# A graph network's indirect transfers: two open at a time instead of eight

## The chip, the cores and the metric

The kernel runs on one core of a Trainium2 chip. Its metric is the time of one launch on the device in microseconds. A core has engines that run side by side and meet only at semaphores: TensorE (PE, with PEld for its weight loads), VectorE (DVE), ScalarE (ACT), GpSimd (POOL) and SyncE (SP), which mostly issues transfers. The transfers themselves run on 16 DMA engines that all queues share. A name with a q behind it (POOLq, SPq) is that engine's instruction queue: waits, branches, drains and issued transfers.

## The reference, cut to what matters

Four graph networks follow one another on 50,000 nodes of 128 features and 25,000 edges sorted by destination. Each is added to its input and normalized. The first is a graph attention network of four layers with self loops; only this one and what prepares it is touched by the change.

```python
def _gat_layer(x, src, dst, ea, W, We, a_s, a_d, a_e, b, g, beta):
    h = x @ W
    e = ea @ We
    alpha = h @ a_s
    alpha = alpha[src] + (h @ a_d)[dst] + e @ a_e
    alpha = jax.nn.leaky_relu(alpha, NEG_SLOPE)
    alpha = _segment_softmax(alpha, dst, N)
    out = jax.ops.segment_sum(h[src] * alpha[:, None], dst, num_segments=N) + b
    ...
for l in range(L):
    x = _gat_layer(x, src_f, dst_f, ea_f, W[l], We[l], ...)
```

The relational network, the SAGE network and the tensor product network behind it gather rows by `src` in the same way, each with its own code.

## The kernel before

**Two kinds of rows.** Most nodes receive no edge and have only their self loop, so a layer of attention is a plain product and a norm for them. These rows are worked through densely, in 98 blocks of 512 rows (`NBLK`). Nodes with incoming edges are worked through by edge slots: 25,088 slots, 196 columns (`K`) of 128, in 49 blocks of four columns (`KG`). A run of slots with one destination is summed by a scan.

**Stages.** Each stage is a `Pass` (`with Pass(...)`): five instruction streams, one for an engine, and at its end a drain on each and a barrier of all engines (lines 75 to 78). GpSimd leaves a stage that issued indirect transfers with a drain of its queue. The stages that matter here, in order:

- The map stage `dense0` (pass `x`): 98 blocks of `x @ W` into the table `gat_rows`, loads and stores issued by SyncE. Beside them GpSimd scatters the node map: 196 indirect transfers (line 858) of 128 pieces of 16 bytes each.
- The first attention stage (pass `p0`): `PlainLayers` runs three dense layers over all 98 blocks. GpSimd first gathers 196 columns by destination into four slots at the end of `H` (line 2308, a ring of its own that SyncE's stores free), and then, in `gather_rows` (line 2271), the 196 columns of rows by source into `H`. Each lands in a place of its own, 128 rows of 544 bytes. VectorE and TensorE end the stage with a short chain of steps for the logits (`Logits`), which waits for the columns by destination only.
- `soft0` and `d0`: the softmax of the layer and its 49 slot blocks, without GpSimd. They read all of `H`.
- Then for layers 1 to 3 again a stage (`p1` to `p3`), in which `gather_rows` fills `H` anew, 196 columns of 528 bytes a row, while `Plain` runs 32 or 33 dense blocks of everything behind the attention network, and after it `soft` and `d` of the layer.
- The stages of the other networks, with rings of their own.

**The ring.** An indirect transfer increments a semaphore by 16 when it has landed. Both loops use `RING` semaphores in turn, and transfer c waits first until transfer c - `RING` has landed on the same semaphore, so at most `RING` are open. The buffers don't ask for it: source and destination of each are its own. At the loop's end GpSimd waits for all semaphores. The waits stand in GpSimd's queue, in which nothing else stands during these loops, so only later transfers of the same loop and the end of the stage are behind them. In `gather_rows`:

```python
if c >= RING:
    pool.wait_ge(got[c % RING], c // RING * 16)
pool.indirect_dma_start(kn.H[:, c, 0:width], None, table, ...).then_inc(got[c % RING], 16)
...
for j in range(RING):
    pool.wait_ge(got[j], len(range(j, K, RING)) * 16)
```

Of the kernel before, what the change touches and what calls it, by code (L numbers as in the profile page):

```python
# [27 lines left out]
R_DST, R_SRC, R_TYPE, R_SH, R_LEN, R_TE = 0, 1, 2, 4, 8, 24  # L28
MUL = 32
PEEL = 10  # L30
RING = 8
EW = 320


# [124 lines left out]
class Kernel:  # L159
# [653 lines left out]
    def dense0(self):  # L813

        a, K, NP, NBLK, ident = self.a, self.K, self.NP, self.NBLK, self.ident
        with Pass(self.nc, "x") as q:
# [6 lines left out]
            pM = [q.ps(f"M{j}", 2) for j in range(2)]  # L823
            xin, stored, xstored, placed = q.sems("rows_in", 4), q.sems("stored", 4), q.sems("x_stored", 4), q.sems("map_placed", RING)
            tr, tk, mm_, om, xm, ir = (q.sem(n) for n in ("turned", "turned_kept", "product_made", "result_ready", "x_ready", "index_ready"))
# [25 lines left out]
            def _(pool):  # L851
# [3 lines left out]
                for c in range(K):  # L855
                    if c >= RING:
                        pool.wait_ge(placed[c % RING], c // RING * 16)
                    pool.indirect_dma_start(pieces, bass.IndirectOffsetOnAxis(mput[:, c:c + 1], 0), self.mapv[:, c // KT, c % KT, :], None,  # L858
                                            bounds_check=bound, oob_is_err=False).then_inc(placed[c % RING], 16)
                for j in range(RING):  # L860
                    pool.wait_ge(placed[j], len(range(j, K, RING)) * 16)

# [2089 lines left out]
```

## Time and profile before

| | before |
|---|---|
| median of 3 runs | 6419.53 us (6415.68 to 6423.09) |
| the profiled execution | 6426.87 us, span 6425.0 us |
| PE busy | 4428.1 us, 69% |
| DVE busy | 3971.1 us, 62% |
| ACT busy | 3099.2 us, 48% |
| POOL busy | 2879.2 us, 45% |
| GpSimd's queue of transfers (q0) | 90944 packets, 180.06 MB, 11.3% of the DMA engines' time |
| SyncE's queue of transfers (q1) | 943252 packets, 915.90 MB, 44.5% |

Since the stages follow one another, these shares are means over stages with different limits. What a stage costs is told by the engine that comes last to its barrier. A POOL group's busy time is the time in which GpSimd writes the descriptors of a transfer, not the time until the data has landed. The idle time behind it is the time before an instruction of the group, with what ended it: "issue" where the profile shows nothing that was waited for.

### The profile page before, as it was taken

Reading aid. Unit: us, or ns where it says so; the run is one execution under the profiler, and the core shown is the slowest. Engines: PE = TensorE matmul, PEld = TensorE weight load, DVE = VectorE, ACT = ScalarE, POOL = GpSimd, SP = SyncE. Lnnn points to the kernel's source line nnn. Section 1 sums busy time; section 2 is a strip of 40 time slices with the busy share of each in tenths; the row PEclk is TensorE's granted clock in tenths of the full one; section 3 lists DMA queues with packets and bytes.
Section 4 is the critical chain, followed back from the end, with each engine's and each line's share of the span. In section 5 each row is a group of like instructions: output and inputs, shape, how many; then the busy total and the mean of one; then the engine's idle time right before and its main releaser. Section 6 shows DMA issues by size and latency. Waiting matters only on the chain. (4 is left out here: it accounts for less than half of the span.)

```text
span 6425.0 us, 104120 instructions
## 1 busy us (share of the span) xinstructions
PE 4428.1 (69%) x24047; PEld 3647.7 (57%) x24047; DVE 3971.1 (62%) x11854; ACT 3099.2 (48%) x9921; POOL 2879.2 (45%) x2760
## 2 busy tenths in 40 slices
PE   4356678967976996697447977767756666775443
PEld 4345567855765775576435755546644444665443
DVE  0243578988968887897665456767743343445555
ACT  1011367877967896796442144547732122332111
POOL 0065357705701730470000076766556564334777
PEclk9977799988988998898555566767766566667555
DMA  9477899846845864684334434555467454443333
GB/s 78 89 191 210 254 322 320 276 143 195 261 144 158 248 215 148 185 264 166 95 98 125 137 122 141 177 167 166 167 184 212 151 172 138 130 129 129 112 121 102
DMA packets 1084590, 1098.87 MB, mean 171 GB/s; under 512 B 281033, under 2 KB 743931, under 8 KB 1083428
## 3 DMA queue, kind: packets, MB, share of 16 engines
q1 hardware_dynamic: 943252, 915.90, 44.5%
q0 software_dynamic: 90944, 180.06, 11.3%
q10 hardware_dynamic: 50196, 0.80, 2.0%
q8 instruction: 60, 0.98, 0.1%
q14 instruction: 138, 1.13, 0.1%
HBM read 528.86 MB, written 571.06 MB: 171 GB/s over the span
## 5 line engine op out<-in xcount | busy, mean ns | idle before, releaser
L2271 POOL DMA_INDIRECT H<-gat_rows,src_i x784 | 797.5, 1017 | 1072.4 <-POOLq L78 620.2
L1887 POOL DMA_INDIRECT s_G<-sage_rows,src_i x588 | 593.5, 1009 | 559.9 <-PE s_t L1897 266.4
L1669 POOL DMA_INDIRECT r_G<-rel_rows,idx x392 | 443.4, 1131 | 226.1 <-issue 110.6
L1903 PE MATMUL s_o<-s_hT,Ws 128*128 128x512 f32 x294 | 274.9, 1034 | 335.3 <-DVE s_sT L2004 335.3
L1581 DVE TENSOR_TENSOR_SCAN s_agT<-same_run,s_agT,s_t 128x512 f32<-128x512 f32 (+1 forms) x144 | 184.3, 1280 | 369.8 <-PE s_t L1897 363.1
L1189 PE MATMUL d_S<-ones,d_sqT 128*128 128x1 f32 x1568 | 247.7, 279 | 219.6 <-DVE d_ve L1264 219.6
L1189 PEld LDWEIGHTS d_S<-ones,d_sqT 128*128 128x128 f32 x1568 | 238.8, 233 | 259.4 <-issue 203.9
L1669 POOL DMA_INDIRECT r_G<-n_rows,src_i x196 | 213.6, 1090 | 339.4 <-POOLq L78 279.9
L2450 PE MATMUL p_M<-Wg,p_hT 128*128 128x132 f32 x2352 | 345.8, 293 | 21.1 <-DVE p_res L2507 13.6
L1680 PE MATMUL r_t<-r_oh,relv 8*128 8x512 f32 x294 | 227.3, 862 | 171.9 <-issue 71.8
L2507 DVE SCALAR_TENSOR_TENSOR p_res<-p_M,p_rr,cg 128x132 f32<-128x132 f32 x1176 | 334.4, 347 | 13.8 <-PE p_M L2450 12.8
L2450 PEld LDWEIGHTS p_M<-Wg,p_hT 128*128 128x128 f32 x2352 | 307.2, 201 | 51.0 <-issue 41.7
L1581 DVE TENSOR_TENSOR_SCAN r_agT<-same_run,r_agT,r_mT 128x512 f32<-128x512 f32 (+1 forms) x144 | 184.6, 1282 | 227.5 <-ACT r_mT L1714 226.4
L2116 PE MATMUL tp_w<-Wo,tp_agT 128*128 128x129 f32 x784 | 175.2, 413 | 189.9 <-DVE tp_v L2181 189.9
L2308 POOL DMA_INDIRECT H<-gat_rows,dst_i x196 | 195.5, 998 | 237.8 <-POOLq L78 124.0
L2091 POOL DMA_INDIRECT tp_G<-features,src_i x196 | 240.5, 1227 | 127.9 <-POOLq L78 68.4
L1682 PEld LDWEIGHTS r_t<-ident,r_G 128*128 128x128 f32 x1176 | 203.7, 261 | 161.0 <-issue 161.0
L2130 ACT ACTIVATE tp_junk<-tp_v 128x128 f32<-128x128 f32 x196 | 58.1, 297 | 462.5 <-DVE tp_v L2181 462.5
L2116 PEld LDWEIGHTS tp_w<-Wo,tp_agT 128*128 128x128 f32 x784 | 163.5, 317 | 202.8 <-DVE tp_v L2181 102.3
L1903 PEld LDWEIGHTS s_o<-s_hT,Ws 128*128 128x128 f32 x294 | 65.6, 278 | 373.9 <-DVE s_sT L2004 314.2
L858 POOL DMA_INDIRECT gat_rows<-mapv,x_mput x196 | 197.4, 1007 | 167.0 <-issue 167.0
L1213 ACT ACTIVATE d_hs<-d_hs,pl 128x128 f32<-128x128 f32 x784 | 248.4, 398 | 48.6 <-DMA d_hs<-gat_rows 36.8
(450 smaller groups left out, 13865.4 us busy)
## 6 DMA issues: line engine op xcount, KB each, us to landing
gat_rows<-p_res SPq DMA_DIRECT2D x294, 264.0 KB
sage_rows<-p_pl_s SPq DMA_DIRECT2D x294, 256.0 KB
gat_rows<-d_res SPq DMA_DIRECT2D x147, 264.0 KB
d_hs<-gat_rows SPq DMA_DIRECT2D x147, 256.0 KB
s_hT<-sage_slots_t SPq DMA_DIRECT2D x147, 256.0 KB
edge_weights<-mlp_U SPq DMA_DIRECT2D x49, 640.0 KB
tp_U<-edge_weights SPq DMA_DIRECT2D x49, 640.0 KB
gat_rows<-x_x SPq DMA_DIRECT2D x98, 272.0 KB
```

Source lines behind the costliest of these rows:

```text
L1189: mm = pe.matmul(pS[:, k:k + 1], sqT[:, b.s2, k * P:(k + 1) * P], self.ones[:, :], start=True, stop=True)
L1213: last = act.activation(hs[:, b.s4, k, :], hs[:, b.s4, k, :], ACT.Copy, scale=self.pl[:, bass.ds(b.n * KT + k, 1)])
L1581: return v.tensor_tensor_scan(out, kn.same[:, bass.ds(b.n * BLOCK, BLOCK)], rows, 0.0 if first else before, ALU.mult, ALU.add)
L1669: pool.indirect_dma_start(self.G[:, g % 4, k, :], None, table, bass.IndirectOffsetOnAxis(index[:, c:c + 1], 0), bounds_check=bound, oob_is ...
L1680: pe.matmul(pt[:, :], kn.relv[:, l, :], self.oh[:, b.s4, :], start=True, stop=False)
L1887: pool.indirect_dma_start(self.G[:, g % 4, k, :], None, kn.st[self.l], bass.IndirectOffsetOnAxis(kn.idx[:, c:c + 1], 0), bounds_check=boun ...
L1903: pe.matmul(self.po[:, :], kn.Ws[:, l, :], self.hT[:, b.s4, :], start=True, stop=True).then_inc(self.ownm, 1)
L2091: pool.indirect_dma_start(self.G[:, g % 4, k, :], None, kn.f, bass.IndirectOffsetOnAxis(kn.idx[:, c:c + 1], 0), bounds_check=bound, oob_is ...
L2116: mm = pe.matmul(self.pw[b.s2][:, k // 2, (k % 2) * (D + 1):(k % 2 + 1) * (D + 1)], self.agT[:, b.s2, h, k * P:(k + 1) * P], kn.Wo[:, h, : ...
L2271: pool.indirect_dma_start(kn.H[:, c, 0:width], None, table, bass.IndirectOffsetOnAxis(index[:, c:c + 1], 0), bounds_check=bound, oob_is_er ...
L2450: mm = pe.matmul(self.pM[self.bank(b, j)][:, k // 2, (k % 2) * TW:(k % 2 + 1) * TW], self.hT[l][:, b.s2, k * P:(k + 1) * P], kn.Wg[:, l, : ...
L2507: last = v.scalar_tensor_tensor(self.res[l][:, b.s4, k, :], self.pM[self.bank(b, j)][:, k // 2, (k % 2) * TW:(k % 2 + 1) * TW], self.rr[l] ...
```

## The change

The constant `RING` goes from 8 to 2. It is used in two places: the scatters of the node map in `dense0`, where it also sets the number of semaphores, and `gather_rows`, which the four attention stages call (`FirstRows` and `Rows`), again with as many semaphores. The gathers by destination (line 2308) and those of the other networks have rings of their own and stay. No work instruction is added, taken out or moved on any engine, and no data move differs. The wait ahead of transfer c is now for transfer c - 2, and at the end of each loop two semaphores are waited for instead of eight.

```diff
 MUL = 32
 PEEL = 10
-RING = 8
+RING = 2
 EW = 320
```

## Rows read from the trace of the kernel before

**Rows 1.** Stretches: us, busy PE PEld DVE ACT POOL, PE clock, DMA share, GB/s.
```profile
334.00:596.00 262.00, 154.48 (x797) 137.90 (x798) 102.98 (x267) 40.03 (x67) 197.45 (x196) 0.73 0.79 207
...
1027.00:1280.00 253.00, 238.87 (x1888) 215.69 (x1888) 246.39 (x900) 226.24 (x829) 193.90 (x195) 0.99 0.94 293
1281.00:1295.00 14.00, 4.96 (x31) 3.45 (x29) 8.63 (x27) 1.01 (x3) 0.65 (x1) 0.72 0.20 69
```
**Rows 2.** Ring transfers: ns min/median/max, first and last start; idle before: us, count, longest.
```profile
L858 POOL DMA_INDIRECT gat_rows<-mapv,x_mput x196: 966/972/1447, 336.4 to 592.3; - x196
...
L2271 POOL DMA_INDIRECT H<-gat_rows,src_i x196: 992/997/1013, 1026.9 to 1280.7; - x196
L2271 POOL DMA_INDIRECT H<-gat_rows,src_i x196: 992/997/1506, 1495.8 to 1755.7; - x196
L2271 POOL DMA_INDIRECT H<-gat_rows,src_i x196: 992/997/1512, 2636.2 to 2895.5; - x196
...
POOL H L2271 <- issue: 59.7, 196, 0.3
```
**Rows 3.** Line 75, stage ends: queue, durations in ns, first and last start.
```profile
L75 POOLq COMPARE_BRANCH  x1: 38/38/38, 596.3 to 596.3; - x1
...
L75 SPq COMPARE_BRANCH  x1: 43/43/43, 715.4 to 715.4; - x1
...
L75 POOLq DRAIN  x2: 34/3716/7399, 1284.8 to 1295.8; - x2
L75 POOLq EVENT_SEMAPHORE  x2: 17/17/17, 1294.9 to 1294.9; - x2
...
L75 POOLq COMPARE_BRANCH  x1: 38/38/38, 1284.7 to 1284.7; - x1
...
L75 DVEq COMPARE_BRANCH  x1: 47/47/47, 1294.6 to 1294.6; - x1
...
L75 POOLq COMPARE_BRANCH  x1: 33/33/33, 1761.7 to 1761.7; - x1
...
L75 SPq EVENT_SEMAPHORE  x1: 17/17/17, 1861.8 to 1861.8; - x1
...
L75 POOLq EVENT_SEMAPHORE  x2: 17/17/17, 3009.5 to 3009.6; - x2
L75 POOLq COMPARE_BRANCH  x1: 33/33/33, 2901.1 to 2901.1; - x1
...
L75 POOLq COMPARE_BRANCH  x1: 38/38/38, 6419.1 to 6419.1; - x1
```
**Rows 4.** Last transfers of loops in time: start, us, engine, line, idle time before.
```profile
592.28 0.97 POOL L858 DMA_INDIRECT gat_rows<-mapv,x_mput  x1 [0.30 <-issue]
...
1280.65 1.00 POOL L2271 DMA_INDIRECT H<-gat_rows,src_i  x1 [0.30 <-issue]
...
1755.71 1.00 POOL L2271 DMA_INDIRECT H<-gat_rows,src_i  x1 [0.30 <-issue]
...
6416.96 0.97 POOL L2083 DMA_INDIRECT out_dram<-tp_v,put_i  x1 [0.30 <-issue]
```
**Rows 5.** A fourth gather by destination, and the store that waits for it.
```profile
721.17 1.00 POOL L2308 DMA_INDIRECT H<-gat_rows,dst_i  x1 [0.30 <-issue]
...
724.07 0.59 SPq L2293 DMA_DIRECT2D gat_slots<-H  x1
```
**Rows 6.** DMA queues from 1027 to 1280 us: packets, MB, share of 16 engines.
```profile
q1 hardware_dynamic: 58362, 60.16, 71.5%
q0 software_dynamic: 6318, 13.87, 22.4%
```
**Rows 7.** Line 2842 alone, two stretches: us, DVE busy, clock, DMA share, GB/s.
```profile
1600.00:1750.00 150.00, 16.82 (x60) 1.00 0.85 262
1765.00:1850.00 85.00, 10.08 (x36) 1.00 0.45 162
```
## The prediction

> **What bounds the kernel now.** The stages stand one behind the other, with a barrier of all engines between them, so a stage costs as long as its slowest engine. I read the table of stretches first [rows 1], for which engine fills each stretch and how full the DMA engines are; then the transfers of the two rings by stage and the idle time ahead of them [rows 2], for what eight open cost today; then the stage ends [rows 3], for who comes last to each barrier; then single transfers [rows 4, 5], for how long one takes from its start until its waiter goes on.
>
> Today the rings cost nothing. The 196 scatters start at 336.4 and the last at 592.3; the 196 gathers of a layer start 1.30 us apart, about 1.0 us of work and 0.30 us until the next, and in the first stage their idle time is put down to issue alone, 59.7 us before 196 of them and at most 0.3 us before one [rows 2, 4]. With eight open a gather looks back 8 x 1.30 = 10.4 us, and none of the transfers below took more than 6.0.
>
> Who comes last differs by stage [rows 3]. Map stage (scatters): GpSimd is past its last wait at 596.3, SyncE at 715.4; about 119 us of room. First attention stage: GpSimd at 1284.7, and its drain takes 7.40 us more, to 1292.2; VectorE ends at 1294.6 and the barrier is met at 1294.9. Room: under 3 us. Attention stages 1 and 3: GpSimd is done at 1761.7 and 2901.1, the barriers are met at 1861.8 and 3009.5: about 92 and 101 us of room behind the drain. Stage 2 repeats stage 3, here and below, within 0.3 us in what counts, and has no rows of its own. So the first attention stage pays at once, the other three only when their room is used up.
>
> **The price of one turn.** With two open, transfer c starts when c-2 has landed and GpSimd has woken up. Call W the time from a transfer's start until its waiter goes on. Two chains alternate, so a transfer costs W/2, but never less than its 1.30 us. Before, the trace shows no such wait in the rings, so W comes from the places where something does wait for one:
> - quiet, scatter: last scatter of the kernel at 6416.96, GpSimd goes on at 6419.1: 2.2 us [rows 3, 4].
> - quiet, gather: fourth gather at 721.17, the SyncE store that waits for it at 724.07: 2.9 us [rows 5].
> - busy, scatter: 592.28 to 596.3: 4.0 us [rows 3, 4].
> - busy, gather: 1280.65 to 1284.7: 4.05 us; in stage 1 1755.71 to 1761.7 and in stage 3 2895.5 to 2901.1, 6.0 and 5.6 us [rows 2 to 4].
>
> Even the quiet gather gives 2.9/2 = 1.45 us against 1.30, so every gather gets dearer; the open question is by how much while the SyncE transfers run. Bounds: 2.9 below and 6.0 above.
>
> **First attention stage.** The gathers start at 1026.9. Until about 1281 the DMA engines are busy 94% of the time, after that 20% [rows 1]. The three dense layers that cause the traffic do not wait for GpSimd and fill VectorE (246.4 of 253 us), so I leave their end where it is. For W in that stretch I take 4.2: nearest to the 4.05 of the same stage, a little more since that sample lies where the traffic already falls, far from the 6.0 since the gathers' own share of the DMA engines (22.4% [rows 6]) thins out. That is 2.1 us each: 254/2.1 = 121 gathers by 1281. The other 75 go at the quiet 1.45: 109 us, so the last starts at 1390. It lands for the waiter 2.9 us later, and the 7.4 us of drain behind it, today covered by VectorE's logit steps, are now bare: 1400. Against 1294.9 that is **+105 us**.
>
> **Stages 1 to 3.** Here the dense block has a period that hardly depends on the gathers: 60 instructions at four a block in 150 us with gathers, 36 in 85 us without, 10.0 and 9.4 us a block [rows 7]. The DMA share is 85% with the gathers and 45% when they and the loads are over. I take W = 3.9 in the first part (under 4.2, as the share is lower; the samples of 5.6 and 6.0 are one moment of a block each, the same one) and 3.4 in the second, about a third of the way from the quiet 2.9 to the first stage's 4.2. Stage 1: from 1495.8, 136 gathers at 1.95 reach 1761; 60 at 1.70 reach 1863; landing 3.4, drain 7.5: 1874 against 1861.8, +12. Stage 3: from 2636.2, 138 at 1.95 reach 2905, 58 at 1.70 reach 3004, and with the rest it is 3015 against 3009.5: +5.5, and as much for stage 2. Together **+23 us**.
>
> **Map stage.** The same sum with W between 2.2 and 4.0. The room lasts up to (715.4 - 11 - 336.4)/196 = 1.88 us each, W = 3.75. I take 3.4, a little above the middle of 3.1 since the DMA share is 79% as around the 4.0 sample: 196 x 1.7 = 333, done at 670 and drained at 681, hidden by SyncE's stores. **0 us**, and +24 at W = 4.0 (336.4 + 392 + 11 = 740). The six wait instructions fewer at each of five places are under a microsecond together and lie on an idle engine: 0.
>
> Sum: 105 + 23 + 0 = 128 us. The profiled execution took 6426.9 us, of which the span is 6425.0, and the median of the runs is 7.3 lower, so I forecast 6419.5 + 128 = **6547 us**. With quiet W throughout it would be 196 x 1.45 = 284 in the first stage, 1311 and 1321 with landing and drain: +27, and nothing elsewhere.
>
> On the price of a turn the Trainium skill has a rule ("DMA: Bandwidth & Descriptors", Anatomy of one DMA — SWDGE (gpsimd) path): a transfer issued by GpSimd takes about 2.0 us plus its bytes at 436 GB/s. For the 70 KB of one gather (128 rows of 544 bytes) that makes an estimate of 2.2 us, less than two issue spacings, by which two open would be as good as eight. The quiet scatter of this trace agrees (2.2), the quiet gather is above it (2.9), the busy ones are up to 6.0, so the sum goes by those.
>
> **Rivals.**
> 1. *The gathers were in each other's way.* With two open the landing falls to near the quiet value even under traffic. For it: their own 22.4% of the DMA engines. Against: SyncE's queue holds 71.5% in the same stretch [rows 6] and stays. Price: W halfway between 2.9 and 4.05, 3.45: 147 gathers by 1281, 49 more by 1352, 1362 at the end: +67, stages 1 to 3 covered: 6487; all quiet, 6446. Chance 0.15.
> 2. *Landings stay as slow as the worst.* W = 5 in the first stage, 4.45 and 3.9 in the others: 1428 (+133), and +60, +54 and +54, 6720 in all; the 4.0 of the map stage would add its 24. Half of that excess is 6630. For it: the samples of 5.6 and 6.0. Chance 0.15.
> 3. *Two are enough.* Transfers land in under 2.6 us, nothing changes: 6420 us. For it: the scatter of 2.2. Against: no gather sample is under 2.9. Here stands also the case that the wait does not do what it says. It has a semaphore for each slot and a full count, and I see no way around it. Chance 0.03. The Trainium skill's 2.2 us in the paragraph above is this case.
> 4. *Faster.* Fewer open gathers leave the DMA engines to the dense blocks of stages 1 to 3, whose end sets those barriers: 10.0 falls to 9.4 us a block for some 26 blocks a stage, 3 x 26 x 0.56 = 43 us less. It outweighs the first stage only if W there is so near the quiet value that this costs the floor of 27, and the gathers of stages 1 to 3 stay inside their room: 6404. Against: DVE and the block's own chain of steps hold the period, and a count of 15 against 9 blocks is uncertain by half the difference. Chance 0.02.
>
> **How the numbers follow.** The forecast has 0.65: W in the first stage from 3.8 to 4.6, stages 1 to 3 between 0 and +60. The range takes in the first half of rivals 1 and 2: 6480 to 6620. Measurements of this kernel tell about 0.2% (13 us) from no change. Faster 0.02 (rival 4), same 0.03 (rival 3), slower 0.95.
>
> **What would show it.** In the profile after: the gathers' idle time is put down to a DMA landing, not to issue; mean spacing 2.1 us up to 1281 and 1.45 behind it; GpSimd is last to the barrier of the first attention stage, near 1400, and VectorE waits there for about 105 us with nothing else running; the barrier of stage 1 comes some 12 us later behind its own start, those of 2 and 3 some 5.5; the scatters end near 670 and the map stage ends as before. All stages behind the attention layers keep their length. I am wrong if the spacing before 1281 is outside 1.8 to 2.4, if the quiet spacing isn't near 1.45, or if the dense blocks change their pace.

## The result, and the profile after

| | before | two open |
|---|---|---|
| median | 6424.73 us (8 runs) | 6571.82 us (8 runs) |
| ratio | | 1.0238, 95% interval 1.0219 to 1.0256 |
| span of the profiled execution | 6425.0 us | 6578.8 us |

The kernel is 147 us slower by the medians (153 by the means, which the ratio follows); 128 were forecast, and the 6571.8 lie inside the range of 6480 to 6620. Five of the 25 us between 6547 and 6571.8 belong to the kernel before, whose median over all eight runs is 6424.7 and not the 6419.5 of the first three.

The span grew by 153.8 us. The starts of SyncE's drain at line 78, which stands at each stage's barrier, give each stage's length. First the map stage's and the first attention stage's barrier of the kernel before, then of the kernel after, then the two barriers around attention stage 1, before and after (the last two numbers are first and last start):

```profile
L78 SPq DRAIN  x2: 7/7/7, 715.8 to 1295.1; - x2
...
L78 SPq DRAIN  x2: 7/7/7, 1494.2 to 1861.9; - x2
```

```profile
L78 SPq DRAIN  x2: 7/7/7, 716.6 to 1409.8; - x2
...
L78 SPq DRAIN  x2: 7/7/7, 1610.3 to 1996.7; - x2
```

The first attention stage went from 579.3 to 693.2 us, stage 1 from 367.7 to 386.4. Read the same way, stage 2 went from 373.7 to 383.3 and stage 3 from 374.8 to 382.2. That is 114 + 19 + 10 + 7 = 150 of the 154 us. The map stage has 381.5 for 382.0, and the stages behind the attention network differ from before by a few microseconds either way.

The groups of the two rings, from the page of the kernel after (busy, mean ns, idle time before, what ended most of it), with the share of GpSimd's queue of transfers above them, and under them, from the list of waits, what the gathers waited for (us, times, longest):

```profile
q0 software_dynamic: 90944, 180.06, 11.1%
...
L2271 POOL DMA_INDIRECT H<-gat_rows,src_i x784 | 820.1, 1046 | 1304.2 <-POOLq L78 633.2
...
L858 POOL DMA_INDIRECT gat_rows<-mapv,x_mput x196 | 196.6, 1003 | 278.3 <-DMA gat_rows<-mapv,x_mput 151.3
...
POOL H L2271 <- DMA H<-gat_rows,src_i: 611.8, 621, 3.8
```

Against [rows 2] the same transfers do the same work; what is new is the releaser, a DMA landing: 621 of the 784 gathers wait for one. In the first attention stage the gathers split into two parts at about 1285, where the dense layers have given their last product. The rows are the starts until then and from then on (the gather at 1285.7 is in both), then two pieces of the timeline, one of each part:

```profile
L2271 POOL DMA_INDIRECT H<-gat_rows,src_i x117: 991/995/1004, 1027.7 to 1285.7; - x117
...
L2271 POOL DMA_INDIRECT H<-gat_rows,src_i x80: 992/995/1111, 1285.7 to 1399.3; - x80
...
1102.00 0.99 POOL L2271 DMA_INDIRECT H<-gat_rows,src_i  x1 [1.78 <-DMA H<-gat_rows,src_i]
1104.10 1.00 POOL L2271 DMA_INDIRECT H<-gat_rows,src_i  x1 [1.10 <-DMA H<-gat_rows,src_i]
1106.94 0.99 POOL L2271 DMA_INDIRECT H<-gat_rows,src_i  x1 [1.85 <-DMA H<-gat_rows,src_i]
...
1395.06 0.99 POOL L2271 DMA_INDIRECT H<-gat_rows,src_i  x1 [0.42 <-DMA H<-gat_rows,src_i]
1396.53 0.99 POOL L2271 DMA_INDIRECT H<-gat_rows,src_i  x1 [0.47 <-DMA H<-gat_rows,src_i]
1397.91 0.99 POOL L2271 DMA_INDIRECT H<-gat_rows,src_i  x1 [0.39 <-DMA H<-gat_rows,src_i]
```

258.0/116 = 2.22 us each under traffic and 113.6/79 = 1.44 us when it is quiet, against the 1.30 us of before. At the end of that stage (line 75: GpSimd past its last wait, its drain, VectorE at its end, and the wait of all others at the barrier over):

```profile
L75 POOLq DRAIN  x2: 34/3472/6909, 1402.7 to 1410.6; - x2
...
L75 DVEq COMPARE_BRANCH  x1: 47/47/47, 1295.2 to 1295.2; - x1
...
L75 POOLq COMPARE_BRANCH  x1: 38/38/38, 1402.5 to 1402.5; - x1
...
L75 DVEq EVENT_SEMAPHORE  x1: 21/21/21, 1409.8 to 1409.8; - x1
```

In [rows 3] VectorE came last there. Now it stands at its end from 1295.2 to 1409.8, and from 1295 to 1409 no engine but GpSimd has work:

```profile
1295.00:1409.00 114.00, 0.00 (x0) 0.00 (x0) 0.16 (x1) 0.00 (x0) 73.03 (x74) 0.50 0.20 45
```

### The profile page after: what moved, and what is told of

It is laid out like the page before. It is cut to its first block and busy times, and to the rows that moved or that the text cites. A ratio compares the mean times of both kernels' runs of the same rounds, so it can differ in the third digit from the quotient of the medians.

```text
span 6578.8 us, 104105 instructions
## 1 busy us (share of the span) xinstructions
PE 4409.9 (67%) x24047; PEld 3629.6 (55%) x24047; DVE 3971.7 (60%) x11854; ACT 3098.9 (47%) x9921; POOL 2900.9 (44%) x2760
## 5 line engine op out<-in xcount | busy, mean ns | idle before, releaser
L2271 POOL DMA_INDIRECT H<-gat_rows,src_i x784 | 820.1, 1046 | 1304.2 <-POOLq L78 633.2
L1581 DVE TENSOR_TENSOR_SCAN s_agT<-same_run,s_agT,s_t 128x512 f32<-128x512 f32 (+1 forms) x144 | 184.3, 1280 | 370.1 <-PE s_t L1897 363.3
```

The lines of the kernel that those rows point to most:

```text
L1581: return v.tensor_tensor_scan(out, kn.same[:, bass.ds(b.n * BLOCK, BLOCK)], rows, 0.0 if first else before, ALU.mult, ALU.add)
L2271: pool.indirect_dma_start(kn.H[:, c, 0:width], None, table, bass.IndirectOffsetOnAxis(index[:, c:c + 1], 0), bounds_check=bound, oob_is_er ...
```

## The experiments

The first four experiments ran on another chip, the next four on a third; each comes with runs of the kernel before on its own chip (medians 6386.4 and 6389.7 us). The kernels with one open and with pairs ran once each, and so did the last one, beside one run of the kernel before (6433.7 us). What one long stage costs is read from stage lengths as above, where possible against a kernel on the same chip; the length of an attention stage that was left as before varies by up to 3 us between the kernels, and that of the map stage by up to 13.

**Gathers alone, scatters alone.** The constant was split in two.

```diff
-RING = 8
+RING = 2
+MAP_RING = 8
```

> Gathers two open, scatters eight as before. Theory T (the cost is the first attention stage's gathers and what the later three run over their room; the map stage's scatters stay behind SyncE's stores): the whole +147 us of the change, within 5 us, with stages 1 to 3 at +19, +10 and +7 as in the changed kernel. Rival S (the slower scatters cost too, by pushing SyncE's stores or by GpSimd's drain coming late): 5 to 25 us less than the changed kernel, so +122 to +142.

Measured: 6518.9 us, ratio 1.0202 (1.0155 to 1.0248), +132 us. With 2 and 8 exchanged, only the scatters are held back:

> Scatters two open, gathers eight. Theory T: within 5 us of the kernel before; the scatters still take 1.88 us each and GpSimd leaves its drain at about 715, 1 us before SyncE is done. Rival S: +5 to +25 us, with a map stage longer by as much.

Measured: 6383.7 us, ratio 0.9993 (0.9975 to 1.0012), -3 us. The +132 lies outside T's range and inside S's; the second run decides between them, since there the scatters cost nothing. By stage the +132 is 689.7 us for 580.2 in the first attention stage and 378.2, 375.9 and 380.2 for 365.8, 374.6 and 374.7 in the three behind it, 110 + 19, with the kernel of the second run as the other side. The room of the map stage is nearly used up, though. These are its scatters and the end of its map stage (line numbers are one higher in this kernel; GpSimd past its last wait, its drain, and SyncE):

```profile
L859 POOL DMA_INDIRECT gat_rows<-mapv,x_mput x196: 964/970/1458, 327.4 to 683.0; - x196
...
L76 POOLq COMPARE_BRANCH  x1: 38/38/38, 685.8 to 685.8; - x1
L76 POOLq DRAIN  x1: 6921/6921/6921, 685.9 to 685.9; - x1
L76 SPq COMPARE_BRANCH  x1: 42/42/42, 693.0 to 693.0; - x1
```

GpSimd is done at 692.8 and SyncE at 693.0. In the changed kernel it is 714.9 and 716.1.

**The first stage alone, the later three alone.** The ring's size became that of the list of semaphores that a stage hands over, and the list of the first stage, then that of the later three, was cut to two.

```diff
-        if c >= RING:
-            pool.wait_ge(got[c % RING], c // RING * 16)
+        if c >= ring:
+            pool.wait_ge(got[c % ring], c // ring * 16)
...
-... self.got = ..., q.sems("edge_rows_in", RING)
+... self.got = ..., q.sems("edge_rows_in", 2)
```

> Only the gathers of the first attention stage two open. Theory T: this stage pays from the first late gather on, +114 us (the changed kernel's difference of that stage), all else as before. Rival (part of the cost is moved into later stages or comes from them, for instance by the order in which rows were written): under +100 or over +128.

Measured: 6482.8 us, ratio 1.0140 (1.0100 to 1.0180), +96 us, with an interval from +64 to +115 that does not settle it. The stage's length does: its barriers, and under them those of the next experiment's kernel, in which this stage still has eight open.

```profile
L78 SPq DRAIN  x2: 7/7/7, 703.0 to 1391.3; - x2
```

```profile
L78 SPq DRAIN  x2: 7/7/7, 701.4 to 1283.9; - x2
```

688.3 against 582.5: +106 us (+108 against the kernel with slow scatters). Its stages 1 to 3 are within 1 us of those of the kernel with slow scatters.

> Only the gathers of attention stages 1 to 3 two open. Theory T: each has about 100 us of room, and 196 gathers at 1.9 us plus the drain run 7 to 19 us over it: +36 us in all. Rival (the dense blocks of these stages slow down or speed up when fewer gathers are open): their last product moves against the stage's start by more than 3 us, and the sum is outside +30 to +42.

Measured: 6407.5 us, ratio 1.0028 (1.0008 to 1.0047), +21 us. By stage, against the kernel with only the first stage changed: 383.3 for 366.0, 378.0 for 374.8, 378.8 for 373.8, together +25.5. That is less than the +36 expected. The dense blocks do not move: VectorE's last step at line 2842 stands 360.7 and 367.9 us behind the start of stages 1 and 2, against 360.0 and 369.0 with eight open. So the size was off and not the mechanism: a stage pays only what runs over its room, the difference of two numbers near 370. Mean spacings of 1.90, 1.88 and 1.88 us, for 1.92, 1.91 and 1.89 in the changed kernel, are worth 2 to 5 us a stage. The two parts add up: 106 + 25.5 = 132, the +132 of both together on that chip. The changed kernel's own pair of traces gives 150.

**Three, four and one open.** `RING = 3`:

> Three open. In the changed kernel a gather's landing under the first stage's traffic took 4.0 us on average and the next one followed 0.26 us behind. Theory D (a landing takes as long as the SyncE traffic makes it, and little depends on how many gathers are open): spacing (4.3 + 0.26)/3 = 1.5 to 1.6 us in the first attention stage, 1.30 when it is quiet; the stage's end +35 to +50 us, stages 1 to 3 and the map stage covered: +35 to +50 in all. Rival O (gathers in each other's way: landing grows by half a microsecond for each one more that is open): the landing comes to 4.5 and more and the gain over two open is smaller, +60 to +80 us.

Measured: 6419.0 us, ratio 1.0056 (1.0037 to 1.0074), +29 us, with an interval from +24 to +47. The first attention stage took 623.6 us. `RING = 4`:

> Four open. Theory D: (4.5 + 0.26)/4 = 1.19 us, under the 1.30 us that GpSimd needs for one, so only the slowest landings are felt: 0 to +12 us, all in the first attention stage. Rival O: landing at 5 us or more, 1.3 to 1.4 us each, +15 to +30 us.

Measured: 6393.0 us, ratio 1.0011 (0.9993 to 1.0029), +3 us, with an interval from -4 to +19: no difference that the times can tell. The trace does show one. The first attention stage took 587.6 us, for 579.3 to 582.5 in the three kernels with eight open there, and GpSimd comes last in it: its drain is over 8 us after VectorE is at its end (idle time of its gathers, then the end of the stage):

```profile
  DMA H<-gat_rows,src_i: 18.4, 36
...
L75 DVEq COMPARE_BRANCH  x1: 47/47/47, 1286.1 to 1286.1; - x1
...
L75 POOLq EVENT_SEMAPHORE  x2: 17/17/17, 1294.4 to 1294.5; - x2
```

Of the 196 gathers of that stage 36 waited for a landing, 18.4 us in all. `RING = 1`:

> One open, so each landing is taken alone. Theory D: 3.6 to 3.9 us in the first stage's traffic and 2.6 when it is quiet; the gathers there take (3.75 + 0.26) x 65 until the dense layers are done and 2.86 x 131 behind, its end is near +370 us; stages 1 to 3 and the map stage take 196 times 3.4 to 3.7 us, each some 300 us over; 1550 to 1800 us in all. Rival O (own crowd is most of the delay): about 2.9 us in traffic as well, 1300 us or less in all.

Measured: 7725.5 us (one run), +1336. Gathers of the first attention stage, three open under traffic and when quiet, then four open throughout, then one open under traffic and when quiet:

```profile
L2271 POOL DMA_INDIRECT H<-gat_rows,src_i x164: 994/999/1007, 1010.0 to 1267.4; - x164
...
L2271 POOL DMA_INDIRECT H<-gat_rows,src_i x33: 996/1000/1375, 1267.4 to 1309.5; - x33
```

```profile
L2271 POOL DMA_INDIRECT H<-gat_rows,src_i x196: 991/997/1013, 1018.9 to 1283.2; - x196
```

```profile
L2271 POOL DMA_INDIRECT H<-gat_rows,src_i x65: 991/995/1004, 1235.7 to 1491.0; - x65
...
L2271 POOL DMA_INDIRECT H<-gat_rows,src_i x131: 995/995/1012, 1494.1 to 1861.5; - x131
```

The spacings are 1.58 and 1.32 us, 1.36, and 3.99 and 2.83. The trace also records when each of a transfer's 16 increments lands; from a gather's start to the last of them, averaged over the gathers of the first attention stage while the dense layers run (only those with all 16 increments on record: all 65 with one open, 101 of 116 with two, 137 of 163 with three, but only some two thirds of them with four and with eight), it is

| open | 1 | 2 | 3 | 4 | 8 (before) |
|---|---|---|---|---|---|
| landing under traffic, us | 3.70 | 4.04 | 4.12 | 4.39 | 4.54 |
| landing when quiet, us | 2.55 | 2.61 | 2.58 | | |

The columns come from more than one chip (one, three and four open from the third); on the first experiments' chip two open gave 3.9 to 4.0 for the 4.04. Of the 2.0 us by which a landing with eight open is above the quiet one, some 1.15 remain when a gather is alone, and about 0.85 come from its neighbours. Both sides of the dispute have a part. Theory D has the larger: its prices for the first stage hold (+41 to +44 us with three open, +5 to +8 with four), though the whole with three, +29, is under its +35, and O's +60 to +80, +15 to +30 and landings of 5 us with four open did not come. With one open the total fell between the two, since I had priced stages 1 to 3 and the map stage as if the traffic lasted for all 196 transfers; it ends halfway and the rest goes at 2.8 us (2.4 for scatters). The first attention stage, priced in two parts, came to 949.5 us, +367 to +370 against the 579 to 583 with eight open, where +370 was expected.

**Pairs.** At most two gathers open, but both must land before two more go.

```diff
-        if c >= RING:
-            pool.wait_ge(got[c % RING], c // RING * 16)
+        if c >= RING and c % RING == 0:
+            for j in range(RING):
+                pool.wait_ge(got[j], c // RING * 16)
```

> At most two gathers open as in the changed kernel, but in pairs: both landed before two more go (scatters unchanged at two open, one by one). The two-chain picture: a pair takes one spacing of 1.30 plus the landing of its later one plus 0.26, so (1.30 + 4.0 + 0.26)/2 = 2.8 us each in the first stage's traffic and (1.30 + 2.6 + 0.26)/2 = 2.08 when quiet, against 2.23 and 1.44; that stage ends about 185 us later than with the changed kernel's 0.0, hence near +240 to +300 us against before, stages 1 to 3 near 2.5 us each, some +110 to +130 each: +580 to +680 in all. If GpSimd's own work and not the landing set the pace, the pairs cost no more than the changed kernel.

Measured: 7097.9 us (one run), +708, more than the +580 to +680 expected. The first attention stage took 829.6 us, +250 and inside its range (though the expected 2.8 and 2.08 us make only some +215, so that range was summed too high); stages 1 to 3 took 522.7, 524.1 and 523.1, some 150 more each where 110 to 130 were expected, with 2.62 us between gathers in stages 1 and 2. The gathers of its first attention stage, in traffic and quiet, and three of the quiet ones:

```profile
L2272 POOL DMA_INDIRECT H<-gat_rows,src_i x88: 991/995/1002, 1015.1 to 1270.9; - x88
...
L2272 POOL DMA_INDIRECT H<-gat_rows,src_i x108: 991/995/1012, 1274.3 to 1521.3; - x108
...
1401.73 0.99 POOL L2272 DMA_INDIRECT H<-gat_rows,src_i  x1 [0.30 <-issue]
1405.01 0.99 POOL L2272 DMA_INDIRECT H<-gat_rows,src_i  x1 [2.29 <-DMA H<-gat_rows,src_i]
1406.31 0.99 POOL L2272 DMA_INDIRECT H<-gat_rows,src_i  x1 [0.30 <-issue]
```

2.94 and 2.31 us each, where 2.8 and 2.08 were expected: landing sets the pace, and the number open alone does not. Between the start at 1401.73 and the next at 1405.01 are 3.28 us, of which the landing of this gather is 2.51; the remaining 0.77 are more than the 0.26 of a single wait, and in 96 pairs of this stage they are 0.77 to 0.79. Two waits ahead of one instruction cost half a microsecond more than one; why was not tried. It makes a quarter of a microsecond for each gather, or 50 us for each of the four stages, and the expected sum had only the 0.26.

**Without the stores of the dense layers.** In the first attention stage SyncE's stores of the three dense layers were taken out, with the waits for them on SyncE and VectorE, and two stay open as in the changed kernel. A stage of its own ahead of it fills the three tables with rows of the first, so that the later stages have rows to gather; the result is another one. Of the edit the line of the stores is shown.

```diff
-        return [(load, 0, kn.NBLK)] + self.each(store, 2) + self.ends()
+        return [(load, 0, kn.NBLK)] + self.ends()
```

> Everything two open as in the changed kernel, but the stores of the three dense layers in the first attention stage are left out (294 transfers of 264 KB); a stage of its own ahead of it fills the three tables with rows of the first table, so later stages read other numbers and the result is another one. Read is the first attention stage alone. Theory D (SyncE's transfers make a landing slow): with only the loads of 256 KB a block beside them, the gathers by source land in 2.6 to 3.0 us while the dense layers run and follow one another in 1.43 to 1.65 us, against 4.0 and 2.2 in the changed kernel. Rival (what slows them is something else that happens while the dense layers compute, not SyncE's queue): above 1.9 us each. The time of the whole says nothing, as the filling adds a stage of some 150 to 400 us.

Measured in that stage, gathers while the dense layers run, and all engines in a stretch of it:

```profile
L2287 POOL DMA_INDIRECT H<-gat_rows,src_i x153: 992/996/1007, 1409.0 to 1652.8; - x153
...
1410.00:1650.00 240.00, 231.10 (x1844) 208.91 (x1843) 238.53 (x877) 220.92 (x811) 148.48 (x150) 1.00 0.42 101
```

243.8/152 = 1.60 us each, and landings of 2.84 us on average. The same stretch in the changed kernel:

```profile
1030.00:1280.00 250.00, 238.94 (x1880) 216.03 (x1880) 242.81 (x890) 225.86 (x827) 110.51 (x112) 0.99 0.88 271
```

TensorE, VectorE and ScalarE are as busy in both (VectorE 99% and 97%); the DMA share is 42% for 88% (SyncE's queue alone 22.6% for 72.2%), and the landing falls from 4.04 to 2.84 us. So it is SyncE's transfers, its stores above all, and not the computing beside them that make a landing slow. One open had shown that the neighbours are not the main part, this run shows what is.

**Not tried.** A single semaphore for the whole ring, so that whichever of the open transfers lands first opens the next. It would tell what the fixed order of the waits costs.

## Why the prediction held, and where it was off

1. *What bounds the stages.* Right. The first attention stage had no room and paid at once; stages 1 to 3 paid what ran over some 100 us; the map stage paid nothing. The dense work kept its pace: VectorE is at its end at 1295.2 for 1294.6, and VectorE's last step at line 2842 stands 361.1 us behind the start of stage 1 for 361.7.
2. *First attention stage, +105, measured +114.* 121 gathers were to start by 1281, at 2.10 us; 113 had by then and 117 by 1285.7, at 2.22. The quiet 1.45 was 1.44. The quiet part began 4.7 us later than taken and held 79 spacings for 75, which puts the last start at 1399.3 for 1390. The drain behind it took 6.9 us for 7.4. W was taken as 4.2; landing plus wake-up is 4.04 + 0.26 = 4.30, and the spacing is more than half of it. That W came so near is in part luck. The 4.05 was one gather, the last, where the traffic was falling; over the whole stretch the kernel before has landings of 4.54 us, W = 4.80, which by the same sum makes some +127 (an estimate). With two open they fell to 4.04, and the two errors went against each other.
3. *The term that was missing.* W/2 takes the two chains as independent. They are not: the waits stand in one queue in order, and a transfer whose turn has come also waits behind its slower neighbour. With one open, spacing less landing is 3.99 - 3.70 = 0.29, the wake-up. With two, spacing is above half of (landing + 0.26) by 0.07 in the first stage, by 0.06 in stage 1 (1.92 and 1.86) and by 0.09 for the scatters (1.88 and 1.79). Over 196 transfers that is 11 us in stage 1, 10 and 7 in stages 2 and 3 (surplus of 0.05 and 0.04), and 17 for the scatters. Landing plus wake-up in the three stages was 3.73, 3.71 and 3.71 on average, a little under the 3.75 that the forecast took on average, and gives back 2 to 4 us a stage; shorter drains and 195 spacings for 196 give back 2 more. What is left is about the 7, 4 and 2 us by which the stages were short. That this surplus is the order of the waits is worked out and was not tried by itself. For it: when quiet, where every landing is nearly the same, it is gone (1.44 and (2.61 + 0.26)/2 = 1.435).
4. *Stages 1 to 3, +23, measured 19 + 10 + 7 = 36.* The spacings were taken as 1.95 and 1.70; they are 1.97 to 2.01 in the first three quarters of stage 1 and 1.69 in the last. The chip of the first experiments gave 25.5. A sum that is a small rest of a large room carries the whole error of the spacing: 0.05 us each is 10 us.
5. *Map stage, 0, measured 0.* Right in the time and 34 us off in the step: the scatters were to end near 670 and ended at 704, at 1.88 us each for 1.70. That is exactly the 1.88 at which the room was worked out to end; GpSimd's drain was over 1.2 us before SyncE, so that nothing was paid is in part luck. W had been taken as 3.4, a little above the middle of the two samples, 2.2 and 4.0; the spacing makes it 3.76, of which 3.57 are landing and wake-up, and of the samples the one taken beside traffic (4.0) was the nearer.
6. *The rivals.* Rival 1 had a true part: with fewer open a landing fell from 4.54 to 4.04. It did not fall near the quiet value. Rival 3, and with it the Trainium skill's fixed cost of about 2.0 us plus the bytes ("DMA: Bandwidth & Descriptors", Anatomy of one DMA — SWDGE (gpsimd) path), fell. Alone and without traffic a scatter of 128 pieces of 16 bytes lands in about 2.1 us, near that fixed cost, but a gather of 128 rows of 544 bytes, for which the estimate was 2.2, takes 2.55, and 3.7 beside SyncE's transfers even alone. Rival 4 fell with the dense blocks that kept their pace.

## What to carry to other kernels

A ring of n open transfers costs next to nothing as long as n times the issue spacing is longer than the mean landing under the traffic of that stage plus the wake-up: here 4 x 1.30 = 5.2 us against 4.4 + 0.3. It costs nothing at all only when that product is longer than the slowest landing: with four open landings went up to 6.1 us, and the stage without room paid 5 to 8; with eight, 10.4 us are above the slowest on record, 6.9. Three open cost 29 us and two 147. Take the landing from the traffic of the stage itself and not from a quiet place, as a mean over many transfers where the trace records the increments and not from one sample, and read for each stage how much room the issuing engine has before it comes last to the barrier, its drain included. Where a stage pays only what runs over a large room, a small error in the spacing decides the whole price, so give it a wide range.

## What the runs showed of the hardware

- **Waking up costs 0.26 us.** In the gathers by destination, which wait for SyncE's stores, the next gather starts 0.26 us after the last recorded increment in all 37 cases in which GpSimd waited.
- **GpSimd's drain behind these rings** takes about 7 us although every transfer has been waited for, and grows by some 0.08 us with each semaphore of the ring. At the end of the map stage it was 6.83, 6.92, 7.00, 7.08 and 7.41 us with one, two, three, four and eight. The row of the run with two open and slow scatters stands above; this is the one with one open:

```profile
L75 POOLq DRAIN  x1: 6834/6834/6834, 915.3 to 915.3; - x1
```

  Where it is covered by another engine's work it costs nothing; in the first attention stage of the changed kernel it is all on the path. At the end of the kernel's last stage, with another ring, it was 4.95 us. What it does in that time no run here shows.
- **A scatter of 128 pieces of 16 bytes lands in 3.3 us beside the map stage's traffic with eight open and with two** (3.32 and 3.31), where the gathers of the first attention stage gained half a microsecond. With one open it is 3.30. These small transfers did not get in each other's way.
